# Turning the first network's layer result through DRAM instead of on TensorE

## The edit

After each tile of O is scaled in layer 0, SP stores it to a DRAM tensor `mid`. Four loads, two issued by SP and two by ScalarE, bring it back with its 32 x 32 blocks in turned places into XB, which shares memory with the raw weights. VectorE transposes inside the blocks into F, the buffer that also receives x_t, and F is split into HT. The TensorE transposes go. The weighted sum stands after two N instead of three, the scaling right behind the statistics, and the low parts of the last four N behind the scaling; the mask of the second half of the scores stands behind the turn.

```diff
-def network0(nc, core, x, x_t, ..., ln_a, ln_b, out):
+def network0(nc, core, x, x_t, ..., ln_a, ln_b, mid, out):
+    LEAD = 2
+    BLOCK = 32
...
-            order += [("N", l, g, i) for i in range(KC)]
+            order += [("N", l, g, i) for i in range(LEAD)]
             order += [("C", pl, pg, t) for t in range(GT)]
-            order += [("N", l, g, i) for i in range(KC, 2 * KC)]
-            order += [("H", l, g, t) for t in range(GT - 1)]
-            order += [("T", nl, ng, c) for c in range(KC)] if nl else []
-            order += [("H", l, g, GT - 1)]
+            order += [("N", l, g, i) for i in range(LEAD, 2 * KC)]
+            order += [("H", l, g, t) for t in range(GT)]
...
+        staging = sb("staging", [P, RAW * KC * D])
+        XB = staging[:, 0:KC * GT * P].rearrange("p (c n) -> p c n", c=KC)
...
+        yg = mid.rearrange("(g t p) d -> g p t d", p=P, t=GT)
+        ybg = mid.rearrange("(g r i) (c q j) -> g q i c r j", r=GT * P // BLOCK, i=BLOCK, q=P // BLOCK, j=BLOCK)
...
+        def load_blocks(engine, it, g, part):
+            engine.wait_ge(y_out, (it * PAIR + g + 1) * (GT * 16))
+            for q in part:
+                rows = XB[q * BLOCK:(q + 1) * BLOCK, :, :].rearrange("i c (r j) -> i c r j", j=BLOCK)
+                engine.dma_start(rows, ybg[g][q]).then_inc(xb_in, 16)
...
 # SP
+            def turn(it, g):
+                for t in range(GT):
+                    sp.wait_ge(o_ready, (it * PAIR + g) * GT + (t + 1))
+                    sp.dma_start(yg[g][:, t], O[g][:, t, :]).then_inc(y_out, 16)
+                load_blocks(sp, it, g, range(0, QUARTERS // 2))
             def step(it):
                 sp.wait_ge(a_free[0], it + 1)
                 blocks(A[0], ag[(it + 1) * PAIR], a_in[0])
-                for c in range(KC):
-                    sp.wait_ge(xt_lo, (it * PAIR + 1) * KC + c + 1)
-                    load_x_t(it + 1, 0, c)
                 sp.wait_ge(a_free[1], it + 1)
                 blocks(A[1], ag[(it + 1) * PAIR + 1], a_in[1])
+                turn(it, 0)
+                turn(it, 1)
                 sp.wait_ge(p_done, it * (2 * INST) + 2 * INST)
                 blocks(AT[0], atg[(it + 1) * PAIR], a_in[0])
-                sp.wait_ge(x_free[0], it + 1)
-                load_x(it + 1, 0)
+                for c in range(KC):
+                    sp.wait_ge(t_lo, (it * PAIR + 1) * KC + c + 1)
+                    load_x_t(it + 1, 0, c)
                 for c in range(KC):
                     sp.wait_ge(xt_lo, (it * PAIR + 2) * KC + c + 1)
                     load_x_t(it + 1, 1, c)
...
 # TensorE
-            def head(it, l, g):
-                pe.wait_ge(o_ready, it * PAIR + g + 1)
-                for c in range(KC):
-                    ps = start(("T", l, g, c), it)
-                    for t in range(GT):
-                        last = pe.transpose(ps[:, t * P:(t + 1) * P], O[g][:, t, c * P:(c + 1) * P], ident[:, :])
-                    last.then_inc(bank_full, 1)
...
-                            pe.wait_ge(drained, jobs.drained(("T", l, g, k), it))
+                            pe.wait_ge(t_lo, (it * PAIR + g) * KC + k + 1)
...
 # ScalarE
-                    split_n(it, l, g, range(0, KC))
-                    if not nl and not (k and last):
+                    if k == 0:
                         for c in range(KC):
-                            split_x(it + (k == INST - 1), ng, c)
+                            split_x(it, ng, c)
+                    split_n(it, l, g, range(0, LEAD))
+                    if k == INST - 1 and not last:
+                        for c in range(KC):
+                            split_x(it + 1, ng, c)
                     if k < PAIR and not first:
                         normalise(it - 1, k)
-                    split_n(it, l, g, range(KC, 2 * KC))
+                    split_n(it, l, g, range(LEAD, 2 * KC))
+                    if nl:
+                        act.wait_ge(xt_made, (it * PAIR + ng) * KC)
+                        load_blocks(act, it, ng, range(QUARTERS // 2, QUARTERS))
                     split_h(it, l, g, 0)
                     split_h(it, l, g, 1)
-                    exps(it, l, g)
-                    split_h(it, l, g, 2)
+                    exps(it, l, g, range(0, 1))
                     if nl:
                         split_t(it, nl, ng)
+                    exps(it, l, g, range(1, 2))
                     split_p(it, l, g)
+                    split_h(it, l, g, 2)
                     split_h(it, l, g, 3)
...
 # GpSimd
                     mask_exp(it, l, g)
+                    split_p(it, l, g)
                     split_h(it, l, g, 2)
-                    split_p(it, l, g)
+                    split_h(it, l, g, 3)
...
-                    split_h(it, l, g, 3)
...
 # VectorE
+            def turn(it, l, g):
+                dve.wait_ge(xb_in, (it * PAIR + g + 1) * (QUARTERS * 16))
+                if g == 0:
+                    dve.wait_ge(xt_lo, (it * PAIR + 2) * KC)
+                else:
+                    dve.wait_ge(t_lo, (it * PAIR + g) * KC)
+                for c in range(KC):
+                    dve.transpose(F[:, c, :], XB[:, c, :]).then_inc(xt_made, 1)
             def split_t(it, l, g):
...
-                    dve.scalar_tensor_tensor(lo, ps[:, :], 0.0, hi, ALU.max, ALU.subtract).then_inc(drained, 1)
+                    dve.scalar_tensor_tensor(lo, F[:, c, :], 0.0, hi, ALU.max, ALU.subtract).then_inc(t_lo, 1)
...
                     if not none_before:
                         statistics(it, *before)
-                    split_n(it, l, g, 3)
                     if not none_before:
                         factors(it, *before)
-                        ended.update(scale(*before[1:], range(0, 2)))
-                    split_n(it, l, g, 4)
-                    if not none_before:
-                        ended.update(scale(*before[1:], range(2, GT)))
-                    split_n(it, l, g, 5)
+                        ended.update(scale(*before[1:], range(GT)))
+                    for i in range(LEAD, 2 * KC):
+                        split_n(it, l, g, i)
...
-                    mask_scores(it, l, g)
+                    mask_scores(it, l, g, range(0, 1))
+                    if nl:
+                        turn(it, nl, ng)
+                        split_t(it, nl, ng)
+                    mask_scores(it, l, g, range(1, 2))
                     add_bias(it, l, g, 2)
-                    if nl:
-                        split_t(it, nl, ng)
```

More of the change, by code:

```diff
@@ L119, in __init__, with network0 @@
         self.all_stored = (STEPS + 1) * 16
-def network0(nc, core, x, x_t, adj, adj_t, w_left, w_right, w_lin_t, b_lin, ln_a, ln_b, out):
+def network0(nc, core, x, x_t, adj, adj_t, w_left, w_right, w_lin_t, b_lin, ln_a, ln_b, mid, out):
+    LEAD = 2
+    BLOCK = 32
     def plan():
@@ L130, in plan @@
             pl, pg = divmod((k - 1) % INST, PAIR)
-            nl, ng = following(k)
-            order += [("N", l, g, i) for i in range(KC)]
+            order += [("N", l, g, i) for i in range(LEAD)]
             order += [("C", pl, pg, t) for t in range(GT)]
-            order += [("N", l, g, i) for i in range(KC, 2 * KC)]
-            order += [("H", l, g, t) for t in range(GT - 1)]
-            order += [("T", nl, ng, c) for c in range(KC)] if nl else []
-            order += [("H", l, g, GT - 1)]
+            order += [("N", l, g, i) for i in range(LEAD, 2 * KC)]
+            order += [("H", l, g, t) for t in range(GT)]
         return order
@@ L173, in network0 @@
         scratch, scratch2 = sb("scratch", [P, 8]), sb("scratch2", [P, 4, GT])
-        raw = [sb(f"raw{i}", [P, KC, D]) for i in range(4)]
+        RAW = 4
+        staging = sb("staging", [P, RAW * KC * D])
+        raw = [staging[:, i * KC * D:(i + 1) * KC * D].rearrange("p (k h) -> p k h", k=KC) for i in range(RAW)]
+        XB = staging[:, 0:KC * GT * P].rearrange("p (c n) -> p c n", c=KC)
         stage = [r[:, :, :] for r in raw] + [o[:, 0:KC, :] for o in O]
@@ L184, in network0 @@
         ht_hi, n_hi = sem("ht_hi"), sem("n_hi")
+        y_out, xb_in, xt_made, t_lo = sem("y_out"), sem("xb_in"), sem("xt_made"), sem("t_lo")
         u_full, u_masked, u_added = sem("u_full"), sem("u_masked"), sem("u_added")
@@ L203, in network0 @@
         WARM = 18
+        def load_blocks(engine, it, g, part):
[3 more added lines that the diff above has]
+                engine.dma_start(rows, ybg[g][q]).then_inc(xb_in, 16)
+        QUARTERS = P // BLOCK
         block = ctx.enter_context(nc.Block())
@@ L212, in next_weight @@
             def next_weight(i):
-                sp.dma_start(raw[i % len(raw)][:, :, :], core.next_mats[i][0].rearrange("(k p) h -> p k h", p=P)).then_inc(core.next_w_in[i], 16)
+                sp.dma_start(raw[(i + 2) % RAW][:, :, :], core.next_mats[i][0].rearrange("(k p) h -> p k h", p=P)).then_inc(core.next_w_in[i], 16)
             def blocks(dst, src, sem):
@@ L251, in _ @@
                 load_x(0, g)
```

(88 more changed lines are left out.)

## What the kernel has to compute

```python
for l in range(2):
    m_left  = einsum('bsh,oh->bso', h, W_left[l])
    m_right = einsum('bsh,oh->bso', h, W_right[l])
    u_left  = einsum('bih,bjh->bij', h, m_left) / temper
    u_right = einsum('bih,bjh->bij', h, m_right) / temper
    u = u_left * adj_tri + u_left * diag_mask + u_right * swapaxes(adj_tri, 1, 2)
    delta_exp_u = exp(u) * adj
    attention = delta_exp_u / (sum(delta_exp_u, axis=2) + 1e-10)
    h_lin = einsum('bsh,oh->bso', h, W_lin[l]) + b_lin[l]
    h = relu(layer_norm(matmul(attention, h_lin), ln_a[l], ln_b[l]))
x = layernorm(x + h)
```

## The kernel as it stood

| What | Value |
|---|---|
| Time, median of 3 runs (lowest to highest) | 1724.31 us (1722.89 to 1726.12) |
| Profiled execution: its own time / its span | 1723.51 us / 1721.8 us |
| Granted TensorE clock, mean | 0.99 |
| PE busy | 1680.1 us (98%) |
| DVE, POOL, ACT busy | 1307.8 us (76%), 933.5 us (54%), 723.4 us (42%) |
| Load of a piece of x_t (256 KB), issue to landing | 4.1 us |
| Store of a whole group (768 KB), issue to landing | 3.7 us |

### One profiled run, no edit

How to read it: one execution, slowest core, us unless ns; L and a number is a source line. 1 busy time by engine, 2 the same in 40 slices (tenths; PEclk the granted TensorE clock), 3 DMA queues, 4 the chain that set the end, 5 groups by cost and what they waited for, 6 DMA issues and landing times. The chain is left out here.

```text
span 1721.8 us, 31190 instructions
## 1 busy us (share of the span) xinstructions
PE 1680.1 (98%) x9758; PEld 1599.3 (93%) x9758; DVE 1307.8 (76%) x3062; ACT 723.4 (42%) x1654; POOL 933.5 (54%) x965
## 2 busy tenths in 40 slices
PE   9999999999999999999799999999999999999994
PEld 7989989999999999999699999999999999999994
DVE  5676775866767676775678887988888888888877
ACT  4243343334334333343344444544454454454442
POOL 5354454535435344444465756657566665656743
PEclk9999999999999999999899999999999999999997
DMA  8012120211202112120331130311303013130201
GB/s 264 12 62 62 41 83 3 76 43 40 82 3 82 40 58 61 40 62 26 86 82 20 56 62 19 79 18 55 61 25 87 4 55 61 37 79 2 72 1 37
DMA packets 167287, 91.94 MB, mean 53 GB/s; under 512 B 121664, under 2 KB 161088, under 8 KB 167232
## 3 DMA queue, kind: packets, MB, share of 16 engines
q1 hardware_dynamic: 167232, 91.25, 19.1%
HBM read 66.06 MB, written 25.17 MB: 53 GB/s over the span
## 5 line engine op out<-in xcount | busy, mean ns | idle before, releaser
L1005 PE MATMUL core_bank<-core_w,n_ht 128*128 128x384 f32 x3456 | 619.8, 336 | 2.8 <-DVE n_hb L1311 2.8
L1005 PEld LDWEIGHTS core_bank<-core_w,n_ht 128*128 128x128 f32 x3456 | 600.4, 188 | 3.1 <-DVE n_hb L1311 3.1
L331 PE MATMUL core_bank<-n_ht,core_w 128*128 128x512 f32 x1728 | 407.4, 392 | 1.1 <-DVE core_w L611 1.1
L331 PEld LDWEIGHTS core_bank<-n_ht,core_w 128*128 128x128 f32 x1728 | 325.2, 189 | 67.5 <-POOL n_ht L517 1.8
L1190 POOL TENSOR_TENSOR n_hl<-n_hb,n_hl 128x384 fp32r<-128x384 f32 x256 | 271.6, 1083 | 75.1 <-ACT n_hl L1108 75.1
L555 POOL TENSOR_TENSOR n_hl<-n_hb,n_hl 128x384 fp32r<-128x384 f32 x128 | 119.6, 945 | 207.2 <-ACT n_hl L441 207.2
L652 DVE TENSOR_TENSOR n_n<-core_bank,n_n 128x512 fp32r<-128x512 f32 x192 | 131.8, 688 | 113.2 <-ACT n_n L425 111.8
L354 PE MATMUL core_bank<-core_w,n_ht 128*128 128x384 f32 x1152 | 215.4, 337 | 0.0
L1108 ACT ACTIVATE n_hl<-n_hb 128x384 fp32r<-128x384 f32 x256 | 128.2, 521 | 203.7 <-DVE n_hb L1311 201.8
L425 ACT ACTIVATE n_n<-core_bank 128x512 fp32r<-128x512 f32 x192 | 114.3, 596 | 231.7 <-PE core_bank L331 231.7
L354 PEld LDWEIGHTS core_bank<-core_w,n_ht 128*128 128x128 f32 x1152 | 200.0, 188 | 2.5
(11 more groups left out here) (124 smaller groups left out, 2371.5 us busy)
## 6 DMA issues: line engine op xcount, KB each, us to landing
n_f<-in_x_t SPq DMA_DIRECT2D x48, 256.0 KB, 4.1
core_x<-in_x SPq DMA_DIRECT2D x16, 768.0 KB, 4.6
x<-core_o SPq DMA_DIRECT2D x16, 768.0 KB, 3.7
core_x<-x SPq DMA_DIRECT2D x16, 768.0 KB, 4.5
out<-core_o SPq DMA_DIRECT2D x16, 768.0 KB, 3.6
n_xb<-x SPq DMA_DIRECT2D x60, 192.0 KB, 4.0
core_a<-in_adj SPq DMA_DIRECT2D x32, 64.0 KB, 3.0
n_at<-in_adj_t SPq DMA_DIRECT2D x32, 64.0 KB, 3.0
```

Of the source, the lines that this page charges most:

```text
L331: last = pe.matmul(ps[:, :], lhsT=W[l][side][a][:, k, c * P:(c + 1) * P], rhs=HT[g][b][:, k, :], start=(k == 0 and j == 0), stop=(k == KC ...
L1005: last = pe.matmul(ps[:, 0:D], lhsT=HT[g][:, a, c, t * P:(t + 1) * P], rhs=W[l][m][b][:, c, :], start=(c == 0 and j == 0), stop=(c == KC - ...
```

## Forecast, written ahead of the run

TensorE, busy in every slice, was taken to bound the first network. Per step 2.8 us saved against about 7 lost, over eight steps net plus 33 us or so, gave 1755 us, range 1710 to 1782; slower 0.69.

## Timing with the edit

Run time went up by 1.5%.

The changed kernel takes 1751.88 us (median of 4 runs, 1747.61 to 1752.28) against 1724.15 us before (median of 4): 1.0154 times as long, 95% interval 1.0136 to 1.0173. The profiled execution took 1752.18 us and has a span of 1750.3 us.

The account below looks back on a forecast made before the run.

Parts of the forecast that it names:

- The saving: TensorE, first network: removing 192 transposes, twelve per turned group at 1.47 us, saves about 23 us, 2.8 a step.
- The chain: Scaling, stores, loads, VectorE transposes: first chunk ready near 25.5 us, TensorE through at about 25, first projection waits about 1 us.
- The second mask waits behind the turn: VectorE: the scores' second mask runs after the turn, so exponentials and low parts reach the next weighted sum about 1.4 us late.
- The second turn later still: Second turn of each step: starts later than the first one, costing about 3 us in all.
- The shared buffer F: Last instance of a step: x_t loads only after the second turn, lands about 10 us in; scores start 2 to 3 us late.
- About 7 us lost a step: Sum per step, first network: 2.8 us saved against about 7 lost; net plus 33 us or so over eight steps.
- the way to a faster kernel: Stores and loads land about 2 us sooner, slack swallows the rest, nearly all transposes saved: 1704 us; faster given 0.25.

Follow-up runs that it names:

- the new order alone: Kernel before with weighted sum after two projections and scaling right behind the statistics; TensorE transposes kept, nothing through DRAM: 1728.35 us, 1.0040 times the kernel before.

## Looking back

### Why the prediction came near, and which of its steps failed

The forecast was 1755 us, slower, and 1751.88 us came. The main cause is the one it named: turning the result through DRAM replaces TensorE work by a chain of transfers that ends after TensorE needs its input, and VectorE, waiting in order for that chain, holds back a mask that the next instance needs. When the loads brought other data and so waited for nothing, with all work left in, the kernel took 1713.68 us, 38.2 us less. The step grew from 102.70 to 105.10 us with the chain and shrank to 100.64 without its wait. Several terms of the sum were off, and that the total came near is in part luck: a term that did not come was made up by costs that the sum left out.

- **The saving: 23 us for the transposes, 2.8 us a step.** Right. The two instances that held them were 1.35 us longer than the others before, 2.7 us a step.
- **The chain: the last tile's store about 3 us, four loads complete 22.5 us into the instance, the first projection about 1 us late.** Nearly right. In the step from 436.81 the stores landed 2.5 us after the last scaling ended, the loads were complete at 23.8 us, and TensorE stood idle for 1.28 us, its start about 1.5 us late. The loads were mis-sized: the four took 7.4 us together instead of the 6 reckoned, with the DMA engines 96% busy (478.3 to 485.7). Two queues gained nothing: in the kernel before, four loads of the same size in the second network, all issued by SP, took about 6.9 us (from 1118.38).
- **The second mask waits behind the turn, so that the weighted sum is about 1.4 us late.** Right in mechanism and size: 1.5 us in each of the two instances that follow a turn. Moving both masks ahead of the turn brought the kernel to 1732.95 us: 2.02 us a step less, and 9.8 us above the kernel before instead of 27.7.
- **The second turn later still, about 3 us in all.** Too high: its delay was reckoned beside TensorE's own. The late weighted sum had already pushed TensorE back by 1.5 us, so the first projection after the second turn waited only some 0.1 us; 1.6 us in all.
- **The shared buffer F makes the load of x_t late and the scores of the last instance 2 to 3 us late.** This step failed: the scores were some 0.1 us late. From the timeline of the changed kernel, that instance (it begins at 515.15):

```profile
514.36 1.85 DVE L679 SCALAR_TENSOR_TENSOR n_ht<-n_f,n_ht 128x512 fp32r<-128x512 f32 x3
...
515.15 4.36 PE L350 MATMUL core_bank<-n_ht,core_w 128*128 128x512 f32 x18
...
519.07 1.42 SPq L233 DMA_DIRECT2D n_at<-in_adj_t  x2
...
520.77 7.79 SPq L236 DMA_DIRECT2D n_f<-in_x_t  x6
...
523.55 0.63 ACT L429 ACTIVATE n_ht<-n_f 128x512 fp32r<-128x512 f32 x1 [2.26 <-DMA n_f<-in_x_t]
524.26 3.79 POOL L540 TENSOR_TENSOR n_ht<-n_f,n_ht 128x512 fp32r<-128x512 f32 x3 [2.04 <-ACT n_ht L429]
...
525.69 0.24 DVE L718 BATCH_NORM_AGGREGATE n_mv<-n_st 128x2 f32<-128x6 f32 x2
...
528.01 1.03 POOL L582 TENSOR_TENSOR n_sd<-n_mv,n_half 128x4 f32<-128x4 f32 x1
...
531.09 3.31 PE L373 MATMUL core_bank<-core_w,n_ht 128*128 128x384 f32 x18
...
534.31 4.57 PE L363 MATMUL core_u<-n_n,n_ht 128*128 128x256 f32 x36
```

  x_t does come late: the third piece is in use 10.3 us into the instance (525.48), and GpSimd's square root (L582) starts 2.0 us after the statistics (L718), behind the low parts (L540). But the delay does not add to the others. TensorE is itself 1.5 us behind from the late weighted sum; counted from the end of that sum, the root is only 1.2 us later than in an undisturbed instance, and there the low parts of the projections are ready 1.3 us before the scores. So the scores start 3.22 us after the linear projection, where 3.15 is undisturbed. Nor was the shared buffer what held the load: F was free at 516.21, but SP sent x_t at 520.77, behind the adjacency blocks (L233), which waited for products of the late mask. With both masks ahead of the turn and F still shared, x_t was sent 1.0 us into the instance, the root waited for its statistics only, and the scores had no gap.
- **About 7 us lost a step, net plus 33 us.** The step loses 5.1 and gains 2.7, plus 2.4 net, where 4.2 was forecast. (Read as 1, 1.4, about 3 and 2 to 3 us, the terms make 7.4 to 8.4, not 7; and the way to a faster kernel, 1704 us, lay below the stated range of 1710 to 1782.) The total came near because the sum also left out what happens once: the second step begins 8.95 us later than before (3.76 us of it appear with the new order alone, without any trip through DRAM), six steps add 14.5 us, the last 2.3 us, the hand-over to the second network and its first instances the rest of the 28.5 us. With the loads that wait for nothing the second step began 6.7 us earlier than in the changed kernel (114.88 against 121.53), so most of the first step's loss is the wait for the chain too.

### What to carry to other kernels

On a kernel whose TensorE never idles, work taken from TensorE is worth its time only if what replaces it is ready before TensorE comes round; lay out the chain against the instance and look for the slack before moving it. An in-order engine that must wait for a transfer should first do all that others need of it: the second mask and its exponentials, moved ahead of the wait, gave back about 18 of the 28 us here. Whatever stands in a queue ahead of a transfer on the critical chain is part of that chain: three loads of x_t put ahead of the stores in SP's queue took the kernel with both masks ahead of the turn from 1732.95 to 1757.23 us.

### What the runs showed of the hardware

The four block loads, in runs of 32 values (128 bytes), keep the DMA engines full at a low rate even when issued from two queues. From the DMA view of the changed kernel, 474 to 487 us in 40 slices (tenths of the engines' time, then GB/s), and the landing times of that stretch:

```profile
DMA  1532799999940000029999999999999991000000
GB/s 28 124 69 52 172 379 364 383 355 369 373 180 5 0 0 0 0 36 144 195 210 216 208 165 144 147 145 143 145 144 146 142 81 11 0 0 0 0 0 0
...
mid<-core_o SPq DMA_DIRECT2D x4, 192.0 KB, 2.2
n_staging<-mid SPq DMA_DIRECT2D x2, 192.0 KB, 5.5
n_staging<-mid ACTq DMA_DIRECT2D x2, 192.0 KB, 5.6
```

The stores, whole rows of 1536 bytes, move at some 370 GB/s, the blocks at about 145 to 215 GB/s at the same busy share. The Trainium skill, page "DMA: Bandwidth & Descriptors", section "Specifications", asks for at least 512 bytes for a transfer at line rate; by that rule the trace agrees, the 128-byte pieces fall below it.

A short wait left the clock alone and a longer one did not. After 1.28 us of idle TensorE the granted clock of the next 3 us was 1.00 in the changed kernel. After 3.57 us, in the kernel that has both masks ahead of the turn and the loads of x_t ahead of the stores, the view of stretches shows (start and end, length, busy us of PE, PEld, DVE, ACT, POOL, granted clock, share of the DMA engines, GB/s):

```profile
388.20:391.00 2.80, 2.77 (x7) 2.27 (x8) 2.62 (x4) 1.25 (x5) 1.89 (x3) 0.56 0.00 0
...
394.00:396.00 2.00, 2.00 (x13) 2.00 (x12) 1.18 (x3) 0.60 (x1) 0.00 (x0) 1.00 0.00 0
```

The mean of 0.56 lies near the lower of the two levels, 1.2 GHz, and the two projections took 5.92 us instead of the 4.72 that they took in the kernel with both masks ahead of the turn and x_t loaded late, where the low parts pace them too, so the wait cost about 1.2 us more than its length. The Trainium skill, page "TensorE: Matmul & The Clock Gate", section "What's actually happening", says that an idle array falls back to half rate and that activity releases it; this trace agrees.
